# A head loop of an attention layer: key-major tiles of 512 queries, heads in pairs in transposes and key products

### Which function is being tuned?

```python
cq = _rms(x @ Wcq, q_norm_w)
qn = (cq @ Wq_nope).reshape(B, T, N_HEAD, NOPE).transpose(0, 2, 1, 3)
qr = _rope((cq @ Wq_rope).reshape(B, T, N_HEAD, ROPE).transpose(0, 2, 1, 3), cos, sin)
q = jnp.concatenate([qn, qr], -1)
k1 = jnp.concatenate([kn, jnp.broadcast_to(kr, (B, N_HEAD, T, ROPE))], -1)
o1 = _attn(q, k1, v1, causal[None, None])          # all earlier keys
o2 = _attn(q, ks, vs)                              # 256 selected tokens
o3 = _attn(q, kw, vw, winmask[None, None])         # a window of 64
o = g[:, 0] * o1 + g[:, 1] * o2 + g[:, 2] * o3
return o.transpose(0, 2, 1, 3).reshape(B, T, N_HEAD * VDIM) @ Wproj
```

### What was edited?

Key-major tiles are up to 512 queries wide instead of 256 (a whole bank for one head), with half as many groups of them, and the exponentials lie in one strip of 6144 columns, each tile in as many as it needs. Two heads lie side by side on the 128 partitions in a transpose and in a key product, where one head lay there twice; every product of a low part reads 76 rows of its tiles instead of 128; the copies and the subtractions behind them are made for odd and even heads apart. The sums of the denominators go to one of the three banks of the scores. The list of steps is a new one. The core of the diff, with two lines of the list:

```diff
-RING = 6
+ROOM = 6 * 1024
+ZS = 6
...
-    pairs, tiles = range(NT // 2), []
-    for p in pairs:
-        tiles.append([(2, 2 * p * 128, 0, PAIR, 0)] + ([(2, (2 * p - 1) * 128, 0, 128, 1)] if p else []) +
-                     [(2, (2 * p + 1) * 128, 128, 128, 0)])
-        tiles.append([(1, 0, 0, PAIR, None), (1, 128, 0, PAIR, None)])
-    for p in pairs:
-        tiles.append([(0, j * 128, 0, PAIR, None) for j in range(2 * p)] +
-                     [(0, 2 * p * 128, 0, PAIR, 2), (0, (2 * p + 1) * 128, 128, 128, 2)])
+    halves, per, tiles = range(N // HALF), HALF // 128, []
+    for p in halves:
+        own = [(2, (per * p + i) * 128, i * 128, min(256, HALF - i * 128), 0) for i in range(per)]
+        tiles.append(own[0::2] + ([(2, (per * p - 1) * 128, 0, 128, 1)] if p else []) + own[1::2])
+        tiles.append([(1, 0, 0, HALF, None), (1, 128, 0, HALF, None)])
+    for p in halves:
+        tiles.append([(0, j * 128, 0, HALF, None) for j in range(per * p)] +
+                     [(0, (per * p + i) * 128, i * 128, HALF - i * 128, 2) for i in range(per)])
     return tiles
...
+score.11.0 far.3.0 far.3.1 far.3.2 value.7.7 value.8.8 add.5 value.9.9 double.k0 value.10.10 far.3.3 far.4.0
+score.11.1 far.4.1 far.4.2
+score.11.2 far.4.3
+score.11.3 far.4.4 far.5.0 turn.1.1 add.6 add.7 add.8
+score.12.0 far.5.1 ysum.1 far.5.2
...
+score.16.0 +rope.w0 far.7.3 far.7.4 turn.1.2 far.7.5 +rope.s value.13.13 far.7.6 far.7.7 join.7 +tr.s +a.w1 +rot.w1 turn.1.3 +tr.w0 value.14.14 value.15.15 value.16.16 +split.tr.s +split.tr.w0 add.10 add.11 add.12 add.13
+score.17.0
...
-        self.unit, used = [], 0
-        for k, (_, _, _, _, w, _) in enumerate(self.tiles):
-            half = k and w < PAIR and self.tiles[k - 1][4] < PAIR and self.unit[-1][1] == 0 and self.tiles[k - 1][0] == self.tiles[k][0]
-            self.unit.append((self.unit[-1][0], 1) if half else (used % RING, 0))
-            used += not half
-        assert used % RING == 0
+        self.place, at = [], 0
+        for _, _, _, _, w, _ in self.tiles:
+            at = 0 if at + QUAD * w > ROOM else at
+            self.place.append(at)
+            at += QUAD * w
+        self.had, holder = {}, [None] * ROOM
+        for n in range(2 * count):
+            cells = slice(self.place[n % count], self.place[n % count] + QUAD * self.tiles[n % count][4])
+            self.had[n % count] = sorted(set(holder[cells]) - {None})
+            holder[cells] = [n % count] * (cells.stop - cells.start)
...
     def parts(self, k):
-        return 2 if self.tiles[k][4] == PAIR else 1
+        return QUAD // (HALF // self.tiles[k][4])
...
-        PT = sb("PT", [128, RING, QUAD * PAIR])
-        TM = sb("TM", [128, 2, 2 * QUAD, 2, DH])
...
+        PT = sb("PT", [128, ROOM])
+        TM = sb("TM", [128, 2, 2 * QUAD, DH])
...
-                    _, g, j = key
+                    g = key[1]
                     after(pe, q, at, ("rope_added", ("rope", g)), bank_free(key, q))
-                    for h in range(QUAD):
-                        last = nc.tensor.transpose(ring(key)[:, h * 128:(h + 1) * 128],
-                                                   TM[:, plan.slot[g], j * QUAD + h, :, :].rearrange("p r c -> p (r c)"), ident[:, :])
+                    for h in range(0, QUAD, 2):
+                        for j in range(2):
+                            c = (h + j) * 128
+                            last = nc.tensor.transpose(ring(key)[:, c:c + 128], TM[:, plan.slot[g], j * QUAD + h:j * QUAD + h + 2, :]
+                                                       .rearrange("p h c -> p (h c)"), ident[:, :])
...
-                    half, h = divmod(key[1], QUAD)
+                    half, u = divmod(key[1], QUAD // 2)
                     after(pe, q, at, key[1] == 0 and ("wk_split", ("wk",)), bank_free(key, q))
-                    cols = slice(half * HALF, (half + 1) * HALF)
-                    nc.tensor.matmul(ring(key), WKH[:, h, :, :].rearrange("p r c -> p (r c)"), CKS[:, cols], start=True, stop=False)
-                    nc.tensor.matmul(ring(key), WKL[:, h, :, :].rearrange("p r c -> p (r c)"), CKS[:, cols],
+                    cols, heads = slice(half * HALF, (half + 1) * HALF), slice(2 * u, 2 * u + 2)
+                    nc.tensor.matmul(ring(key), WKH[:, heads, :].rearrange("p h c -> p (h c)"), CKS[:, cols], start=True, stop=False)
+                    nc.tensor.matmul(ring(key), WKL[:, heads, :].rearrange("p h c -> p (h c)"), CKS[:, cols],
...
-                    p = plan.pair[z]
+                    p = plan.half[z]
...
                     each = HALF // w
-                    by_heads = turning(key).rearrange("p (m w) -> p m w", m=each)
-                    whole, first_half = mask is not None and (x != 0 or w == 128), mask is not None and x == 0 and w == PAIR
+                    by_heads = turning(key)[:, 0:each * w].rearrange("p (m w) -> p m w", m=each)
+                    whole, diagonal = mask is not None and (x != 0 or w == 128), mask is not None and x == 0 and w > 128
                     if whole:
                         add = turned[:, mask:mask + w // 128, :].rearrange("p a n -> p (a n)")
                         nc.tensor.matmul(by_heads, identb[:, :], add[:, None, :].broadcast_to([128, each, w]), start=True, stop=False)
                     for m in range(each):
-                        h, start = part * each + m, p * PAIR + q0
+                        h, start = part * each + m, p * HALF + q0
                         out = turning(key)[:, m * w:(m + 1) * w]
                         nc.tensor.matmul(out, keys[x][:, h, c:c + 128], QH[:, h, start:start + w], start=not whole, stop=False)
-                        last = nc.tensor.matmul(out, upper[x][:, h, c:c + 128], QL[:, h, start:start + w],
-                                                start=False, stop=not first_half and (not whole or m == each - 1))
-                        if first_half:
+                        last = nc.tensor.matmul(out, upper[x][0:DH + ROWS, h, c:c + 128], QL[0:DH + ROWS, h, start:start + w],
+                                                start=False, stop=not diagonal and (not whole or m == each - 1))
+                        if diagonal:
...
-                def denominators(z, q, at):
+                def denominators(key, q, at):
+                    z = key[1]
                     last_add = max(n for n, a in enumerate(plan.adds) if a[0] == z)
-                    after(pe, q, at, ("added", ("add", last_add)))
+                    after(pe, q, at, ("added", ("add", last_add)), turn_free(key, q))
                     for h in range(QUAD):
-                        last = nc.tensor.matmul(P[6 + z % 2][h * VD:(h + 1) * VD, PAIR:], ones[:, :], KT[:, z % 2, h, :],
+                        last = nc.tensor.matmul(turning(key)[h * VD:(h + 1) * VD, :], ones[:, :], KT[:, z % 2, h, :],
                                                 start=True, stop=True)
-                    last.then_inc(s["sum_ready"], 1)
+                    last.then_inc(s["scored"], 1)
...
-                    nc.scalar.activation(TM[:, plan.slot[g], :, :, :], ring(key).rearrange("p (a c) -> p a c", c=DH)[:, :, None, :]
-                                         .broadcast_to([128, 2 * QUAD, 2, DH]), ACT.Copy)\
-                        .then_inc(s["copied"], 1)
+                    after(act, q, at, ("filled", key), old and ("filled", ("tr", old[1])))
+                    nc.scalar.activation(TM[:, plan.slot[g], :, 0:DH - VD], ring(key).rearrange("p (a c) -> p a c", c=DH)[:, :, 0:DH - VD],
+                                         ACT.Copy).then_inc(s["copied"], 1)
 
                 def round_turned(key, q, at):
-                    _, g, j = key
-                    c = (2 * int(g[1:] or 0) + j) * 128
-                    dst = {"q": QH, "w": KW, "s": KS}[g[0]]
+                    g = key[1]
                     after(act, q, at, ("filled", key))
-                    nc.scalar.activation(dst[:, :, c:c + 128], ring(key).rearrange("p (h c) -> p h c", h=QUAD),
-                                         ACT.Copy, scale=0.125 if g[0] == "q" else 1.0).then_inc(s["copied"], 1)
+                    for rows in (slice(0, DH), slice(DH, 128))[:2 if g[0] == "q" else 1]:
+                        for e in range(2):
+                            last = nc.scalar.activation(odd_even({"q": QH, "w": KW, "s": KS}[g[0]], e, rows, tokens(g)),
+                                                        ring(key)[e * DH:(e + 1) * DH, :].rearrange("p (u c) -> p u c", u=2),
+                                                        ACT.Copy, scale=0.125 if g[0] == "q" else 1.0)
+                    last.then_inc(s["copied"], 1)
...
+                    if part == 0:
+                        for old in plan.had[k]:
+                            free += [("weighed", ("value", old)),
+                                     ("added", ("add", max(n for n, a in enumerate(plan.adds) if old in a[4:])))]
```

(166 more changed lines are left out.)

146 lines of the change are left out of this document (52 added, 94 removed).

### Where does the old version spend its time?

How to read it: one execution, slowest core, us unless ns; L and a number is a source line. 1 busy time by engine, 2 the same in 40 slices (tenths; PEclk the granted TensorE clock), 3 DMA queues, 4 the chain that set the end, 5 groups by cost and what they waited for, 6 DMA issues and landing times. The chain is left out here.

```text
span 2988.3 us, 63601 instructions
## 1 busy us (share of the span) xinstructions
PE 2548.2 (85%) x21349; PEld 1943.9 (65%) x21349; DVE 1948.2 (65%) x4075; ACT 1464.9 (49%) x2354; POOL 1438.2 (48%) x1108
## 2 busy tenths in 40 slices
PE   5478896663799999999999999999999999996191
PEld 3256664452577777777777777777777777775070
DVE  3756764685576676776767767767677677674215
ACT  1124453231455655656656566566565665664030
POOL 0204572000265745747557457475574574753424
PEclk7597897866899999999999999999999999997595
DMA  2021110013122021121220211212202112121134
GB/s 104 0 46 45 43 44 9 7 52 82 33 47 50 19 58 30 39 58 27 46 51 19 58 30 39 58 27 46 51 19 58 30 40 58 27 45 41 42 112 65
DMA packets 83320, 131.10 MB, mean 44 GB/s; under 512 B 15296, under 2 KB 56640, under 8 KB 82928
## 3 DMA queue, kind: packets, MB, share of 16 engines
q1 hardware_dynamic: 72368, 112.69, 15.1%
q0 software_dynamic: 4816, 12.13, 2.0%
q10 hardware_dynamic: 5904, 2.71, 0.3%
HBM read 59.85 MB, written 16.00 MB: 25 GB/s over the span
## 5 line engine op out<-in xcount | busy, mean ns | idle before, releaser
L2364 ACT ACTIVATE a_PT<-PS 128x512 f32<-128x512 f32 x1079 | 632.1, 600 | 525.6 <-PE PS L2238 402.0
L2100 POOL TENSOR_TENSOR a_KT<-a_PT 128x512 f32<-128x512 f32 (+1 forms) x241 | 430.2, 1794 | 134.5 <-ACT a_PT L2364 111.9
L2100 POOL TENSOR_TENSOR a_KT<-a_KT,a_PT 128x1024 f32<-128x1024 f32 x192 | 403.6, 2102 | 47.6 <-ACT a_PT L2364 35.0
L2429 DVE TENSOR_REDUCE a_NM<-PS 128x2 fp32r<-128x512 f32 x460 | 301.3, 685 | 146.7 <-PE PS L2190 140.9
L2237 PE MATMUL PS<-a_QH,a_K 128*128 128x256 f32 (+1 forms) x1280 | 374.5, 319 | 0.0
L2088 POOL TENSOR_TENSOR a_TM<-a_R 128x256 f32<-128x256 f32 x306 | 217.7, 736 | 303.1 <-DVE a_R L2399 303.1
L2237 PE MATMUL PS<-a_QH,a_KSW 128*128 128x256 f32 (+1 forms) x1232 | 362.0, 323 | 0.0
L2443 DVE TENSOR_REDUCE a_MX<-PS 128x1 f32<-128x512 f32 (+3 forms) x432 | 273.0, 666 | 125.0 <-PE PS L2204 71.3
L2238 PE MATMUL PS<-a_QL,a_K1B 128*128 128x256 f32 (+1 forms) x1280 | 325.7, 280 | 0.0
L2201 PE MATMUL PS<-a_K,a_QH 128*128 128x512 f32 (+3 forms) x768 | 260.7, 397 | 0.0
L2237 PEld LDWEIGHTS PS<-a_QH,a_K 128*128 128x128 f32 x1280 | 246.1, 192 | 15.9 <-issue 6.6
(11 more groups left out here) (430 smaller groups left out, 5893.1 us busy)
## 6 DMA issues: line engine op xcount, KB each, us to landing
a_KWB<-a_KSW SPq DMA_DIRECT2D x68, 256.0 KB, 3.2
a_K1B<-a_K SPq DMA_DIRECT2D x32, 512.0 KB, 5.5
a_XC<-latents SPq DMA_DIRECT2D x17, 512.0 KB, 3.6
a_CKS<-latents SPq DMA_DIRECT2D x17, 512.0 KB, 4.6
a_CF<-latents SPq DMA_DIRECT2D x17, 448.0 KB, 4.2
c_EX<-in_experts SPq DMA_DIRECT2D x1, 4608.0 KB, 18.2
a_WK<-in_wk SPq DMA_DIRECT2D x17, 256.0 KB, 4.5
a_KSW<-a_KSW SPq DMA_DIRECT2D x17, 256.0 KB, 5.1
```

What stands on the lines that cost most here:

```text
L2100: nc.gpsimd.tensor_tensor(total, one_in, other_in, ALU.add).then_inc(s["added"], 1)
L2364: nc.scalar.activation(PT[:, u, to:to + HALF], turning(key), ACT.Exp).then_inc(s["taken"], 1)
L2429: ins = nc.vector.tensor_reduce(out, bank.rearrange("p (a n) -> p a n", a=2), AX.X, ALU.max, negate=True)
```

### How long did it take before?

| what | value |
| --- | --- |
| time, median of 3 runs | 2985.64 us (2984.97 to 2986.77) |
| profiled execution, its own time | 2989.96 us |
| its span | 2988.3 us |
| busy in the span: PE, DVE, ACT, POOL | 2548.2, 1948.2, 1464.9, 1438.2 us |
| rounding of the key weights, once a pass, first and last start | 805.9, 2605.8 us (16 in all, so 120.0 us a pass) |
| POOL addition of 1024 elements, mean on the page | 2102 ns |
| ACT exponential of 512 elements, mean | 600 ns |
| from one pair of score products to the next with a diagonal mask between, and without | 0.36, 0.24 us |

### What was predicted before the run?

TensorE was taken as the bound, busy 119.21 of 120 us a pass. About 8 us less work, less 1 us of waits, saves 7 x 16 = 112 us: 2873 us, or 2865 with switches saved; range 2820 to 2930.

### Faster or slower?

| what | before | after |
| --- | --- | --- |
| time, median | 2985.3 us (2978.01 to 2986.77) | 2893.31 us (2886.79 to 2904.17) |
| ratio, with its 95% interval | | 0.97 (0.9662 to 0.9739) |
| span of the profiled execution | 2988.3 us | 2885.1 us |
| one pass of the head loop | 120.0 us | 114.95 us |

What follows compares the result with a forecast made beforehand.

Steps and rivals of the forecast that it cites:

- The work: TensorE's work in a pass of the head loop: about 8 us less, to 111 us a pass.
- transposes: TensorE, head loop: transposes go from 72 to 36 a pass, at 0.11 us each 4.0 us less.
- key products: TensorE, head loop: 8 of 16 products of 512 columns go, at 0.23 us each 1.8 us less a pass.
- Score products: TensorE, head loop: same columns in fewer narrow tiles, from about 36.5 to about 33.5 us, 3 us less a pass.
- eight more diagonal masks: Head loop: diagonal masks go from 16 to 24 a pass, at 0.12 us each 1 us more.
- the allowance of 1 us a pass for new waits: Head loop: not all of the 8 us arrives; 1 us a pass goes to new waits, giving 113 us.
- the strip of exponentials: Room stays at 6144 columns, now three full tiles instead of six; named as a source of the 1 us of waits.
- GpSimd's additions of 2048 elements: GpSimd's addition, 2.1 us for 1024 elements, becomes one of 2048; named as a source of the 1 us of waits.
- a turned bank held through copies and subtractions: A transposed bank is held through several copies and two subtractions; named as a source of the 1 us of waits.

### Why was the prediction right, and where it was not?

**What made the kernel faster: TensorE has less work in a pass of the head loop.** It was busy 119.21 of 120 us there before, so every start saved counts. Passes went from 120.0 to 114.95 us. At full clock and without idle time TensorE's work fell from 118.52 to 110.37 us, 8.15 us a pass. Runs of the changed kernel put its parts back: every transpose issued twice gave 3.98 us of work a pass, every key product four times 4.79, so 1.60 for the eight that were saved, and score products cut into the old widths gave 2.16. Together 7.7 of 8.15 us. With the transposes and key products both doubled in one kernel the work rose by 4.72 and not 5.58, so the parts are known to about 1 us. The rest was not taken apart.

**The work, said to fall by about 8 us, did so, and for the reason given**: the columns are the same, and a narrow product costs nearly what one of 256 does. Of the terms, transposes 4.0 (3.98) and key products 1.8 (1.60) were near. Score products were put at 3 and gave 2.16. The 1 us against it, for eight more diagonal masks, was not run; the sum also left out that masks over a whole tile go from 19 to 17 a pass. With 1 us for masks the measured parts would give only 6.7 us, so the masks cost less or something else was saved, and that the total came out so well is in part luck.

**The step that failed is the allowance of 1 us a pass for new waits.** It was 3.1 net: idle time rose from 1.25 to 3.56 us a pass, and the low clock took 1.02 instead of 0.23. As the old 1.25 us are gone (below), the new waits and the clock behind them are 4.4 us. So the forecast, 2865, was 28 us too low, though inside its range (2820 to 2930).

**The place of the waits was half wrong.** The prediction first named the strip of exponentials with room for three full tiles and GpSimd's additions of 2048 elements (4.56 us each). It cost next to nothing: ScalarE's waits for GpSimd fell from 75.3 to 11.2 us over 15 passes, and none of TensorE's waits in the profile is put down to GpSimd. The second, a turned bank held through copies and subtractions, was right in kind. TensorE waits 1.7 us a pass for the split of the queries (25.1 us in 15 passes) and 1.8 us for the row maxima of a whole half of the queries (27.2 us). The first wait goes with the list of steps: the last tiles of a pass read queries 512 to 1023, and in the new list both groups of 256 of them are turned at the top of the next pass, right in front of what reads them; before, one was turned while the last tiles ran and the other behind them, both before the pass was over. That the wide tiles force this is not shown. In the pass shown the last product that reads the old queries starts at 1331 us, the new ones of the first group are rotated at 1338, and they are turned at 1350. No run turned them in between, and none had the tiles narrow and the rest new.

**Two other orders did not help.** With the second group turned later, the wait stood at the first scores that read the first one, 2913.75 us. With the split made to start earlier and the division behind it, TensorE waited 2.5 us a pass for the bank with the sums, 2914.54 us: the split (3.8 us from the first copy to the second subtraction) and the division both use VectorE, and the sums, now in one of the scores' three banks, are due as well.

**The clock fell behind that wait.** In the changed kernel TensorE stands idle for 1.6 us or more at the top of each pass, and in 9 of 15 passes its granted clock is then 0.50, which is the lower of two levels, 1.2 instead of 2.4 GHz, for three to four us; starts of 512 columns lay 0.43 us apart there, 0.23 elsewhere. With every transpose issued twice the longest such wait was 1.2 us and no pass had a low clock; with the division behind the split it was 2.6 us and all 15 had. But with score products in the old widths the wait was as long as in the changed kernel and only 4 passes had it. The Trainium skill (TensorE: Matmul & The Clock Gate, What's actually happening) says that the clock has these two levels and that activity sets them; the trace agrees.

**Two gains were not in the sum.** The kernel before stood idle 1.25 us a pass at the top of its loop, where the branch that closes the loop took 2.1 to 3.8 us; in the changed one it takes 0.22 to 0.27 and there is no such idle time. And the low-part products now read 76 rows of their tiles and not 128, so VectorE no longer clears the rest at the start of the stage: three of the four large clearings took 3.47 us each, and from GpSimd's first instruction of the stage to the first product it was 28.1 us before (716.01 to 744.10) and 14.6 after (708.03 to 722.58). That is 13.5 us once, read from the two traces and not run by itself. Without these two, 20 and 13.5 us, the time would by this estimate have been about 2927 us, at the upper end of the range; so they hid a part of the miss.

**Where the time went in the two profiled executions.** Their spans differ by 103.2 us (the medians by 92, as the profiled execution of the changed kernel was its fastest). The 15 passes between the first and the last rounding of the key weights make 75.7 of it, the clearings 13.5, the stretch from the first product to the first rounding 10.6, and behind the last rounding 4.5 are lost again. The other 8.0 us lie ahead of the stage, in code that the change leaves alone; there the stage's first clearing began between 703.4 and 716.9 us in the nine profiled executions, so they are no gain of the change.

### What carries over to other kernels?

Where an engine is busy 99% of a loop, count its starts and their distances: the sum of what is saved was 8 us and 8.15 were measured, though one term was off by over a quarter. Then ask of the larger tiles which data they hold, and until when, because what must be made anew for the next pass then moves towards its top; look there whether the list can still put it ahead of its readers. An idle time that is opened there can cost twice, by itself and by the clock behind it: here waits and clock took three times the 1 us that was allowed.

### What did the runs show of the hardware?

- The branch that closes a loop can cost TensorE microseconds, and the length of the loop does not tell alone when. Counted in the traces, TensorE had 1792 instructions a pass in the changed kernel, 1840 with every key product four times and 1864 with every transpose twice, and queue q8 moved no instruction packet after the first pass. With waits for a long-reached constant added there were 1888, and packets in one pass (9). With transposes and key products twice 1880, with the old widths of scores 2016, in the kernel before 2438, and packets in every pass (9 to 11). The branch took 4.6 to 6.5 us with both doubled, 6.4 in that one pass with added waits, 2.1 to 3.8 in the kernel before, and 0.21 to 0.27 wherever there were no packets. Behind these branches TensorE's longest idle times were 6.0 us with both doubled, 6.0 with added waits and 2.2 in the kernel before. The Trainium skill (Runtime: NRT & Kernel Launch, Instruction fetch mechanics) says that TensorE's instruction memory holds 2048 instructions and that a taken branch out of it has to fetch first. The traces agree in part: long branches came with packets. But loops of 1880 and 2016 were fetched anew, and the one with the old widths has packets, a branch of 0.34 to 0.40 us and no idle time. Why they differ is open.

```profile
q8 instruction: 204, 3.34, 0.5%
```

```profile
q8 instruction: 173, 2.83, 0.4%
```

- More work shortened a wait. Transposes issued twice cost 3.98 us of work a pass and only 2.55 us of time: the wait for the queries' split fell from 25.1 to 18.3 us in 15 passes, and the clock stayed full, which gave back 1.02 us a pass.
- GpSimd's addition takes 2.23 ns an element at 2048 (4.56 us) and 2.50 at 512 (1.28 us): one long addition takes 11% less than four short ones.
